# Half-height convolution strips, raised to the other 64 partitions by ScalarE

## The chip, the cores and the metric

The kernel runs on one core of a Trainium2 chip. The metric is device microseconds of one execution; the profile comes from one profiled execution on that core. In profile rows PE is TensorE's matmuls, PEld its weight loads, DVE VectorE, ACT ScalarE, POOL GpSimd and SP SyncE; a q behind a name is the engine's queue, where DMAs are issued.

## The reference, cut to what matters

```python
# x [32, 64, 1024]; per batch b a length len_b and an adapter id
kernel = 2 * Re(sum_n Cs[h, n] * exp(dtA[h, n] * t))      # [64 heads, 1024], one row k_h per head
u = x * (t < len_b)
y = irfft(rfft(u, 2048) * rfft(kernel, 2048))[..., :1024]  # causal convolution along t
x = x + (y + u * D[h]) * (t < len_b)
x = x + einsum('bsi,boi->bso', x, weight[adapter_id_b])     # 1024 x 1024 weights
```

## The kernel before, in words

There are two stages. The first convolves each of the 64 heads with its row; the second, the adapter stage, multiplies the result by the adapters' weights, one slot of two batches at a time.

The 64 heads are worked in NG = 8 groups of GH = 8, each of four pairs of heads (k = 0 to 3). The convolution of one head is a product with a Toeplitz matrix. Its 128-row band, the strip, lies in `strips[:, k, e, :]`, e being the head of the pair: row p holds the head's row shifted right by p elements, 1024 words on each of 128 partitions, 512 KB. Each 32-bit word holds two float16 parts, the high part of the value and the rest. The matmuls read a strip as 128x128 blocks of one part or the other.

For each group a ring of work goes through all engines:

- VectorE makes `phase` (`angles`), ScalarE its sine (`sines`), VectorE the product with the magnitudes (`factors`). ScalarE then swaps the two halves of the partitions into `swapped` (`exchange`, L550 and L551, two copies of 64 partitions x 256), GpSimd makes `left` of it (`left_factor`, L458, L463, L466), and TensorE makes the group's rows (`k_rows_made`, L1063). VectorE scales them, ScalarE rounds to the high part (`k_high`, L558), VectorE subtracts (`k_low`, L775), and ScalarE issues the store to `k_row` in DRAM (`store_k`, L562).
- SyncE waits for that store and issues `copy_rows` (L325), a DRAM-to-DRAM copy that puts 32 copies of each row into `k_padded`, 1152 KB for a group. A row of strips then starts at its own offset in one of these copies.
- SyncE issues two strips per pair (`load_strips`, L335), once the copy has landed and the pair's bank has been through the convolution of the group before. Its order for a group g of 1 to 6 is: strips of pairs 0 and 1 of g, the copy of g + 1, strips of pairs 2 and 3 of g. In group 0 all strips come ahead of the copy of group 1. Behind groups 2 and 5 stands a 1 MB load of weights each.
- ScalarE also sums |x| of a group (`sum_x`, L573, four ACTIVATEs of 128 x 512 with their accumulator reads) and rounds x to float16 (`x_high`, L582), which waits for the convolution of two groups before.
- TensorE runs, for a group g of 1 to 5: pairs 0 and 1 of g, the rows of g + 2, pair 2, the sum for x of g + 2, pair 3. `convolve` (L1080) is 48 matmuls of a pair: 2 heads, 8 blocks, 3 products of parts. VectorE masks the result (L814) and GpSimd adds it to `z` (L473).

ScalarE's order in the loop over g (4 to 7) is `sines(g)`, `x_high(g-1)`, `exchange(g)`, `sum_x(g)`, `k_high(g)`, `store_k(g)`. The orders are written out by hand, and an engine takes its instructions in that order, waits included.

The adapter stage (L1141) runs 48 matmuls of float32 parts per slot, once all convolutions have gone into the first slot's inputs. Its stores (L388, L390) write the 64 partitions of one batch of `o_tile` each.

Of the kernel before, what the change touches and what calls it, by code (L numbers as in the profile page):

```python
# [26 lines left out]
def ssm_conv_then_adapter_kernel(nc, x_in, control_in, params_in, w_in, out):  # L27
# [11 lines left out]
    ALU = mybir.AluOpType  # L39
# [3 lines left out]
    P = 128  # L43
# [9 lines left out]
    KROW = L + P  # L53
    COPIES = 32
    RUN = P // COPIES
    Q = 4
    CQ = NB // Q
    SLOTS = (B + NA) // 2
# [19 lines left out]
    with ctx:  # L78
        def sem(name):
            return ctx.enter_context(nc.semaphore(name))  # L80
# [145 lines left out]
        k_rows = k_row[:, P:KROW].rearrange("(g h) (a b) -> g a h b", g=NG, a=S)  # L226
        k_dram = nc.dram_tensor("k_padded", [H, COPIES, KROW], f32, kind="Internal")

        def strip_source(h):

            return bass.AP(tensor=k_dram, offset=h * COPIES * KROW + P, ap=[[KROW - RUN, COPIES], [-1, RUN], [1, L]])


        params_loaded = sem("params_loaded")
# [24 lines left out]
        k_stored, k_copied = sem("k_stored"), sem("k_copied")  # L259
        zeros_ready, zeros_stored = sem("zeros_ready"), sem("zeros_stored")  # L260
        strip_in = [[sem(f"strip_in{k}_{e}") for e in range(2)] for k in range(NPAIR)]
        conv_done = sem("conv_done")
        masked = sem("masked")
        added, added_last = sem("added"), sem("added_last")
# [43 lines left out]
        @block.sync  # L308
        def _(sp):
            sp.dma_start(params, params_in).then_inc(params_loaded, 16)  # L310
            sp.dma_start(control, control_in).then_inc(control_loaded, 16)

            for g in range(NG):
                sp.dma_start(z_group[:, g, :], x_in[g]).then_inc(x_arrived[g % 2], 16)
                if g > 0:

                    sp.wait_ge(x_arrived[(g - 1) % 2], 16 * ((g - 1) // 2 + 1))
                    sp.sem_inc(x_loaded, 1)
            sp.wait_ge(x_arrived[(NG - 1) % 2], 16 * (NG // 2))
            sp.sem_inc(x_loaded, 1)  # L320

            def copy_rows(g):

                sp.wait_ge(k_stored, 16 * (g + 1))
                sp.dma_start(k_dram[g * GH:(g + 1) * GH].rearrange("h q n -> q h n"),  # L325
                             k_row[g * GH:(g + 1) * GH].unsqueeze(0).to_broadcast([COPIES, GH, KROW])
                             ).then_inc(k_copied, 16)

            def load_strips(g, k):

                if g > 0:

                    sp.wait_ge(conv_done, (g - 1) * NPAIR + k + 1)
                for e in range(2):
                    sp.dma_start(strips[:, k, e, :], strip_source(g * GH + 2 * k + e)).then_inc(strip_in[k][e], 16)  # L335

            def load_weights(s, adapter, q):
                if not (isinstance(s, int) and s == 0):

                    sp.wait_ge(w_lo_ready, Q * (s - 1) + q + 1)  # L340
                sp.dma_start(raw(s, q).rearrange("p c n -> p (c n)"),
                             w_in[bass.ds(adapter, 1), q].rearrange("o p n -> (o p) n")
                             ).then_inc(raw_in[q], 16)

            sp.wait_ge(zeros_stored, 16)
            copy_rows(0)
            for g in range(NG - 1):

                sp.wait_ge(k_copied, 16 * (g + 1))
                for k in range(NPAIR):  # L350
                    load_strips(g, k)
                    if k == (NPAIR - 1 if g == 0 else 1):
                        copy_rows(g + 1)
                if g in EARLY_QUARTERS:
                    if g == EARLY_QUARTERS[0]:
                        sp.wait_ge(least_ready, 1)
                        first_adapter = sp.value_load(least_adapter[0:1, 0:1], min_val=0, max_val=NA - 1)
                    load_weights(0, first_adapter, EARLY_QUARTERS.index(g))

            sp.wait_ge(k_copied, 16 * NG)  # L360
            for k in range(NPAIR):
                load_strips(NG - 1, k)

            sp.wait_ge(table_ready, 1)
            for q in (2, 3):
                load_weights(0, first_adapter, q)

            def weights_ahead(s):

                first = field(sp, s, F_FIRST, 1)  # L370
                adapter = field(sp, s, F_ADAPTER, NA - 1)
                with sp.If(first == 1):
                    for q in range(Q):
                        load_weights(s, adapter, q)
                with sp.Else():
                    for q in range(Q):

                        sp.wait_ge(raw_in[q], 16 * s)
                        sp.sem_inc(raw_in[q], 16)

            def store_slot(s, par):
                b0 = field(sp, s, F_B0, B - 1)
                b1 = field(sp, s, F_B1, B - 1)
                two = field(sp, s, F_TWO, 1)

                sp.wait_ge(out_act, s + 1)
                sp.wait_ge(out_dve, s + 1)
                sp.dma_start(out[bass.ds(b0, 1)].rearrange("o h n -> (o h) n"),  # L388
                             o_tile[0:H, par, :]).then_inc(stored[par], 16)
                sp.dma_start(out[bass.ds(b1, 1)].rearrange("o h n -> (o h) n"),  # L390
                             o_tile[H:P, par, :], cond=two == 1).then_inc(stored[par], 16)

            def slot(s, par, t):
                weights_ahead(s + 1)
                store_slot(s - 1, 1 - par)

            def finish_last(m, par):
                store_slot(m + 1, par)

                for parity, value in ((par, 16 * (m + 3 - par)), (1 - par, 16 * (m + 1 + par))):  # L400
                    sp.wait_ge(stored[parity], value)
                    sp.sem_inc(all_stored, 1)

            weights_ahead(1)
            slot_loop(sp, slot)
            last_slot(sp, finish_last)
            sp.wait_ge(all_stored, 2)
# [3 lines left out]
        def _(pool):  # L411
# [26 lines left out]
            chain.link(nc.gpsimd.affine_select(out=ident[:, :], in_=ident[:, :], compare_op=ALU.is_equal, fill=0.0,  # L438
                                               base=0, pattern=[[-1, P]], channel_multiplier=1))
            constant.link(nc.gpsimd.memset(values[:, 0:1], 1.0))  # L440

            pool.wait_ge(params_loaded, 16)
            chain.link(nc.gpsimd.memset(skip_row[:, :], 0.0))
# [72 lines left out]
        def _(act):  # L516
# [36 lines left out]
            def k_high(g):  # L553

                act.wait_ge(k_scaled_ready, g + 1)
                if not (isinstance(g, int) and g == 0):
                    act.wait_ge(k_stored, 16 * g)
                nc.scalar.copy(k_tile[:, :, :, 0], k_scaled[:, :, :]).then_inc(k_hi_ready, 1)  # L558

            def store_k(g):  # L560
                act.wait_ge(k_out, g + 1)
# [14 lines left out]
            def x_high(g):  # L576

                act.wait_ge(x_scale_ready, g + 1)
                if not (isinstance(g, int) and g < 2):
# [3 lines left out]
                                     z_group[:, bass.ds(g, 1), :].rearrange("p o n -> p (o n)"), ACT.Copy,  # L583
                                     scale=x_scale[:, bass.ds(g, 1)]).then_inc(x_hi_ready, 1)

            sines(0)
            act.wait_ge(zeros_ready, 1)
            act.dma_start(k_row[:, 0:P], mid[0:H, 0, 0, 0:P]
# [15 lines left out]
            exchange(2)  # L604

            x_high(1)
            sum_x(2)
            sines(3)
            k_high(2)
            store_k(2)  # L610
            exchange(3)
            x_high(2)
            sum_x(3)
            k_high(3)
            store_k(3)
            with act.Fori(4, NG) as g:
                sines(g)
                x_high(g - 1)
                exchange(g)
                sum_x(g)  # L620
                k_high(g)
                store_k(g)
            x_high(NG - 1)

            def split_high(s, quarters=range(Q)):
                for q in quarters:
# [47 lines left out]
                nc.scalar.copy(o_tile[:, par, 0:HALF], slot_ps[par][0][:, :]).then_inc(out_act, 1)  # L674

            split_high(0, [0, 1])
            act.wait_ge(table_ready, 1)

            first_slot = [field(act, 0, f, B - 1) for f in (F_B0, F_B1)]
# [13 lines left out]
        def _(dve):  # L693
# [76 lines left out]
            def k_low(g):  # L770

                dve.wait_ge(k_scaled_ready, g + 1)

                dve.wait_ge(k_hi_ready, g + 1)
                v.tensor_tensor(k_tile[:, :, :, 1], k_scaled[:, :, :], k_tile[:, :, :, 0], ALU.subtract  # L775
                                ).then_inc(k_out, 1)

            def powers_of_two(bound, exponent_, negated, scale, inverse, link):
# [273 lines left out]
        def _(pe):  # L1052
# [15 lines left out]
            def convolve(g, k):  # L1068

                if k == 0:  # L1070
                    pe.wait_ge(x_lo_ready, g + 1)
                if not (isinstance(g, int) and g == 0):

                    pe.wait_ge(masked, 2 * ((g - 1) * NPAIR + k + 1))
                for e in range(2):
                    pe.wait_ge(strip_in[k][e], 16 * (g + 1))
                    col = (2 * k + e) * COL
                    for d in range(NB):
                        for k_part, x_part in ((0, 0), (0, 1), (1, 0)):
                            last = mm(conv_ps[k][:, e * COL + d * B:(e + 1) * COL], strips16[:, k, e, k_part, d, :],  # L1080
                                      x16[:, bass.ds(g % 2, 1), x_part, col:col + (NB - d) * B].rearrange("p o n -> p (o n)"),
                                      start=(d == 0 and k_part == x_part), stop=(d == NB - 1 and k_part == 1))
                last.then_inc(conv_done, 1)
# [7 lines left out]
                mm(x_bound_ps, ones[:, :], x_sums, start=True, stop=True).then_inc(x_bound_summed, 1)  # L1091

            pe.wait_ge(consts, NCONST + 1)
            sum_x_bound(0)
            pe.wait_ge(bound_ready, 1)
            mm(k_bound_ps, ones[:, :], c_over_a[:, 0:H], start=True, stop=True).then_inc(k_bound_summed, 1)
# [95 lines left out]
```

## Time and profile before

| what | us |
|---|---|
| median of 3 runs (lowest to highest) | 370.63 (370.62 to 373.22) |
| the profiled execution's own time | 371.04 |
| its span, first to last instruction | 369.1 |
| TensorE matmuls busy | 314.2 (85%) |
| VectorE busy | 217.2 (59%) |
| ScalarE busy | 152.0 (41%) |
| GpSimd busy | 118.5 (32%) |
| mean granted TensorE clock | 0.958 of full |

A span is shorter than the time by what lies around the instructions, 1.9 us here. Busy shares are means over both stages. Matmuls overlap one another in the records, so a busy share of TensorE is not its peak rate. The DMA engines moved 81.54 MB, 221 GB/s on the mean; strips are 64 of the transfers, with 8.6 us from issue to landing in the median.

### The profile page before, as it was taken

What the parts mean: (1) busy time and instruction counts of PE and PEld (TensorE: products, weight loads), DVE (VectorE), ACT (ScalarE), POOL (GpSimd) and SP (SyncE); (2) the same over time, 40 slices, a digit from 0 to 9 for tenths busy, and PEclk for the clock granted to TensorE, in tenths of its full rate; (3) what the DMA queues carried; (4) which work ended last, traced back from release to release, by engine and by line L of the source; (5) the groups of instructions that cost most, each with busy time, mean ns of one, the idle gap of its engine ahead of it and who ended that gap; (6) DMA issues with size and microseconds to landing.
All of it is one profiled execution on the core that took longest, in us unless ns stands there. A gap on an engine that the chain in (4) does not pass through costs nothing.

```text
span 369.1 us, 8266 instructions
## 1 busy us (share of the span) xinstructions
PE 314.2 (85%) x2584; PEld 274.7 (74%) x2585; DVE 217.2 (59%) x361; ACT 152.0 (41%) x210; POOL 118.5 (32%) x133
## 2 busy tenths in 40 slices
PE   0055887399779869899799999999999999999993
PEld 0055787399669869899688888888888888888882
DVE  5977797658866862778722962375222592186200
ACT  1947666132615250142622642655112762174200
POOL 4022048328646492357201810370000430170000
PEclk9998699699969987999999999999999999999999
DMA  7974966999698979996028513921225904842222
GB/s 254 392 292 159 353 231 233 344 419 412 253 375 275 362 277 417 385 411 253 0 59 325 187 30 83 401 86 28 57 57 174 380 14 114 330 181 57 58 59 57
DMA packets 20550, 81.54 MB, mean 221 GB/s; under 512 B 4464, under 2 KB 4656, under 8 KB 16944
## 3 DMA queue, kind: packets, MB, share of 16 engines
q1 hardware_dynamic: 18272, 80.98, 59.3%
q10 hardware_dynamic: 2256, 0.30, 0.5%
q8 instruction: 10, 0.16, 0.2%
q14 instruction: 12, 0.10, 0.1%
HBM read 72.58 MB, written 18.64 MB: 247 GB/s over the span
## 4 chain that ended last, share of the span: by engine, by line
PE 50%; POOL 2%; DVE 1%; issue 1%; ACT 0%; DVEq 0%; ACTq 0%
PE bank L1141 50%; POOL z L473 2%; DVE mid L814 0%; DVE z_lo L990 0%; DVE z L1040 0%; DVE o_tile L1022 0%; ACT z_hi L640 0%; DVEq L990 0%; DVEq L1021 0%; ACTq L640 0%; DVEq L812 0%; ACTq L633 0%; ACTq L685 0%
## 5 line engine op out<-in xcount | busy, mean ns | idle before, releaser
L1080 PE MATMUL bank<-x,strips 128*128 (+6 forms) x1536 | 110.4, 235 | 15.8 <-DMA strips<-k_padded 14.4
L1080 PEld LDWEIGHTS bank<-x,strips 128*128 128x128 f16 x1536 | 104.6, 102 | 21.4 <-issue 15.6
L1141 PE MATMUL bank<-w_hi,z_hi 128*128 128x512 f32 x272 | 83.9, 389 | 2.0 <-DVE z_lo L990 2.0
L1141 PE MATMUL bank<-w_hi,z_lo 128*128 128x512 f32 x272 | 83.8, 389 | 0.0
L1141 PE MATMUL bank<-w_lo,z_hi 128*128 128x512 f32 x272 | 83.7, 389 | 0.0
L492 POOL TENSOR_TENSOR w_raw<-w_raw,ident 128x128 f32<-128x128 f32 x36 | 38.5, 1091 | 117.3 <-DMA w_raw<-in_w 110.3
L473 POOL TENSOR_TENSOR z<-z,mid 128x512 f32 (+1 forms) x31 | 53.9, 1748 | 52.5 <-DVE mid L814 52.4
L1141 PEld LDWEIGHTS bank<-w_hi,z_hi 128*128 128x128 f32 x272 | 51.0, 188 | 13.0 <-issue 2.4
L1141 PEld LDWEIGHTS bank<-w_hi,z_lo 128*128 128x128 f32 x272 | 51.0, 188 | 10.6
L1141 PEld LDWEIGHTS bank<-w_lo,z_hi 128*128 128x128 f32 x272 | 51.1, 188 | 10.6
L990 DVE TENSOR_TENSOR z_lo<-z,z_hi 128x512 fp32r<-128x512 f32 (+2 forms) x36 | 36.1, 1045 | 37.2 <-ACT z_hi L640 37.2
L640 ACT CAST z_hi<-z 128x512 fp32r (+2 forms) x36 | 36.9, 1075 | 25.0 <-issue 8.9
L985 DVE TENSOR_TENSOR w_lo<-w_raw,w_hi 128x2048 fp32r<-128x2048 f32 x18 | 43.3, 2451 | 5.7 <-ACT w_hi L635 5.7
L658 ACT COPY o_tile<-bank 128x512 f32<-128x512 f32 x16 | 9.4, 585 | 75.0 <-PE bank L1141 75.0
L635 ACT CAST w_hi<-w_raw 128x2048 fp32r<-128x2048 f32 x18 | 34.2, 1914 | 13.2 <-POOLq L508 5.8
L1005 DVE COPY o_tile<-bank 128x512 f32<-128x512 f32 x16 | 11.0, 688 | 47.9 <-PE bank L1141 47.9
L814 DVE SCALAR_TENSOR_TENSOR mid<-bank,small,mask 128x256 f32<-128x256 f32 x64 | 27.8, 476 | 9.6 <-PE bank L1080 6.0
L582 ACT ACTIVATE x<-z,small 128x2048 f16<-128x2048 f32 (+1 forms) x8 | 16.0, 2003 | 25.5 <-PE bank L1080 22.0
L801 DVE SCALAR_TENSOR_TENSOR x<-z,small,x 128x2048 f16<-128x2048 f32 (+1 forms) x8 | 20.5, 2561 | 1.2 <-ACT x L582 1.2
L573 ACT ACTIVATE magnitude<-z 128x512 f32<-128x512 f32 (+1 forms) x32 | 19.7, 617 | 0.1
L1091 PE MATMUL bank<-small,ones 128*128 128x4 f32 x16 | 3.1, 265 | 19.1 <-ACT magnitude L573 19.1
L1091 PEld LDWEIGHTS bank<-small,ones 128*128 128x128 f32 x16 | 2.6, 204 | 18.7 <-issue 18.7
(166 smaller groups left out, 191.4 us busy)
## 6 DMA issues: line engine op xcount, KB each, us to landing
strips<-k_padded SPq DMA_DIRECT2D x64, 512.0 KB, 8.6
w_raw<-in_w SPq DMA_DIRECT2D x18, 1024.0 KB, 8.5
k_padded<-k_row SPq DMA_DIRECT2D x8, 1152.0 KB, 6.3
out<-o_tile SPq DMA_DIRECT2D x34, 256.0 KB
z<-in_x SPq DMA_DIRECT2D x8, 1024.0 KB, 5.4
w_raw_early<-in_w SPq DMA_DIRECT2D x2, 1024.0 KB, 10.1
k_row<-k_tile ACTq DMA_DIRECT2D x8, 32.0 KB, 6.8
small<-in_params SPq DMA_DIRECT2D x1, 192.0 KB, 2.4
```

Of the source, the lines that this page charges most:

```text
L473: nc.gpsimd.tensor_tensor(z_pair[:, bass.ds(n, 1)].rearrange("p o e n -> p (o e n)"), z_pair[:, bass.ds(n, 1)].rearrange("p o e n -> p (o ...
L492: nc.gpsimd.tensor_tensor(diagonal, diagonal, ident[:, :], ALU.add).then_inc(diag_ready, 1)
L573: nc.scalar.activation(magnitude[:, k, :], z_pair[:, bass.ds(g * NPAIR + k, 1)].rearrange("p o e n -> p (o e n)"), ACT.Abs, accum_out=x_su ...
L582: nc.scalar.activation(x16[:, bass.ds(g % 2, 1), 0, :].rearrange("p o n -> p (o n)"), z_group[:, bass.ds(g, 1), :].rearrange("p o n -> p ( ...
L635: nc.scalar.copy(w_hi[:, cs, :].rearrange("p c n -> p (c n)"), raw(s, q).rearrange("p c n -> p (c n)")).then_inc(w_hi_ready, 1)
L640: nc.scalar.copy(z_hi[:, par, :, j * H + channels.start:j * H + channels.stop], z_hcb[:, :, channels, bass.ds(b[j], 1)].rearrange("p c h o ...
L801: v.scalar_tensor_tensor(buffer[:, 1, :], z_group[:, bass.ds(g, 1), :].rearrange("p o n -> p (o n)"), x_scale[:, bass.ds(g, 1)], buffer[:, ...
L814: v.scalar_tensor_tensor(mid[:, k % 2, e, :], conv_ps[k][:, e * COL:(e + 1) * COL], xk_inverse[:, bass.ds(2 * n + e, 1)], mask[:, :, :].re ...
L985: v.tensor_tensor(w_lo[:, cs, :], raw(s, q), w_hi[:, cs, :].bitcast(f32), ALU.subtract).then_inc(w_lo_ready, 1)
L990: v.tensor_tensor(z_lo[:, par, :, j * H + channels.start:j * H + channels.stop], z_hcb[:, :, channels, bass.ds(b[j], 1)].rearrange("p c h ...
L1080: last = mm(conv_ps[k][:, e * COL + d * B:(e + 1) * COL], strips16[:, k, e, k_part, d, :], x16[:, bass.ds(g % 2, 1), x_part, col:col + (NB ...
L1141: last = mm(slot_ps[par][half][:, :], left_[:, par, c, :], right[:, c, half * HALF:(half + 1) * HALF], start=(c == 0 and left_ is z_hi and ...
```

## The change

For pairs 2 and 3 (`RAISED`) a strip is loaded to partitions 0 to 63 only, 256 KB. Row p + 64 of a strip is row p shifted right by 64 words, so ScalarE copies `strips[0:64, k, :, 0:960]` to `strips[64:128, k, :, 64:1024]`, both heads of a pair in one instruction; the first 64 words of the upper rows are zero and are set once by GpSimd. `raise_strips(g, k)` waits for both strips of the pair; `convolve` of such a pair waits for it. The float16 high part moves to the upper half of the word. Pairs 0 and 1 are loaded as before.

```diff
+    RAISED = (2, 3)
...
-            return bass.AP(tensor=k_dram, offset=h * COPIES * KROW + P, ap=[[KROW - RUN, COPIES], [-1, RUN], [1, L]])
+            return bass.AP(tensor=k_dram, offset=h * COPIES * KROW + P, ap=[[KROW - RUN, rows // RUN], [-1, RUN], [1, L]])
...
+                rows = N if k in RAISED else P
                 for e in range(2):
-                    sp.dma_start(strips[:, k, e, :], strip_source(g * GH + 2 * k + e)).then_inc(strip_in[k][e], 16)
+                    sp.dma_start(strips[0:rows, k, e, :], strip_source(g * GH + 2 * k + e, rows)
+                                 ).then_inc(strip_in[k][e], 16)
...
+            nc.gpsimd.memset(strips[N:P, RAISED[0]:RAISED[-1] + 1, :, 0:N], 0.0).then_inc(margin_ready, 1)
+            pool.wait_ge(margin_ready, 1)
...
-                nc.scalar.copy(k_tile[:, :, :, 0], k_scaled[:, :, :]).then_inc(k_hi_ready, 1)
+                nc.scalar.copy(k_tile[:, :, :, 1], k_scaled[:, :, :]).then_inc(k_hi_ready, 1)
...
+            def raise_strips(g, k):
+
+                for e in range(2):
+                    act.wait_ge(strip_in[k][e], 16 * (g + 1))
+                nc.scalar.copy(strips[N:P, k, :, N:L], strips[0:N, k, :, 0:L - N]).then_inc(raised, 1)
...
             x_high(1)
+            raise_strips(0, 2)
+            raise_strips(0, 3)
             sum_x(2)
...
             x_high(2)
+            raise_strips(1, 2)
+            raise_strips(1, 3)
             sum_x(3)
             k_high(3)
             store_k(3)
             with act.Fori(4, NG) as g:
                 sines(g)
                 x_high(g - 1)
+                raise_strips(g - 2, 2)
                 exchange(g)
+                raise_strips(g - 2, 3)
                 sum_x(g)
                 k_high(g)
                 store_k(g)
             x_high(NG - 1)
+            raise_strips(NG - 2, 2)
+            raise_strips(NG - 2, 3)
...
             split_high(0, [0, 1])
+            raise_strips(NG - 1, 2)
+            raise_strips(NG - 1, 3)
...
-                v.tensor_tensor(k_tile[:, :, :, 1], k_scaled[:, :, :], k_tile[:, :, :, 0], ALU.subtract
+                v.tensor_tensor(k_tile[:, :, :, 0], k_scaled[:, :, :], k_tile[:, :, :, 1], ALU.subtract
...
+                if k in RAISED:
+
+                    pe.wait_ge(raised, len(RAISED) * g + RAISED.index(k) + 1)
...
-                            last = mm(conv_ps[k][:, e * COL + d * B:(e + 1) * COL], strips16[:, k, e, k_part, d, :],
+                            last = mm(conv_ps[k][:, e * COL + d * B:(e + 1) * COL], strips16[:, k, e, 1 - k_part, d, :],
...
+            pe.wait_ge(margin_ready, 1)
             sum_x_bound(0)
```

## Rows read from the trace of the kernel before

**Rows 1.** The chain of waits in order of time: start, length, what.

```profile
178.23 185.25 PE bank L1141 x816
```

**Rows 2.** Waits of TensorE, whole span: us in total, times, longest.

```profile
PE bank L1080 <- DMA strips<-k_padded: 14.4, 9, 5.8
PE bank L1063 <- POOL left L466: 9.1, 4, 3.4
```

**Rows 3.** Timeline of TensorE, 30 to 180 us: start us, us, instruction.

```profile
71.08 5.03 PE L1080 MATMUL bank<-x,strips 128*128 x48 [5.77 <-DMA strips<-k_padded]
...
119.19 0.69 PE L1063 MATMUL bank<-factor,left 128*32 128x32 f32 x16
...
121.18 3.23 PE L1080 MATMUL bank<-x,strips 128*128 x48 [1.25 <-DMA strips<-k_padded]
...
157.96 15.45 PE L1080 MATMUL bank<-x,strips 128*128 128x256 f16 x240
```

**Rows 4.** Windows: stretch; us; busy us of PE, PEld, DVE, ACT, POOL; clock; DMA.

```profile
core 0: us, PE busy (x) PEld busy (x) DVE busy (x) ACT busy (x) POOL busy (x), PEclk, DMA share, GB/s
...
104.30:108.30 4.00, 3.82 (x29) 3.25 (x30) 3.86 (x6) 0.00 (x0) 1.72 (x1) 0.50 1.03 419
191.60:192.60 1.00, 1.00 (x6) 0.84 (x5) 0.00 (x0) 1.00 (x2) 0.00 (x0) 1.00 1.05 221
```

**Rows 5.** Timeline of SyncE's queue, 30 to 180 us: its transfers.

```profile
63.30 8.32 SPq L335 DMA_DIRECT2D strips<-k_padded  x8
74.58 0.60 SPq L325 DMA_DIRECT2D k_padded<-k_row  x1
...
95.60 0.60 SPq L325 DMA_DIRECT2D k_padded<-k_row  x1
...
145.52 0.61 SPq L325 DMA_DIRECT2D k_padded<-k_row  x1
```

**Rows 6.** Timeline of ScalarE, 20 to 180 us.

```profile
66.93 0.32 ACTq L562 DMA_DIRECT2D k_row<-k_tile  x1
...
96.80 0.41 ACT L550 COPY swapped<-factor 64x256 f32<-64x256 f32 x1
...
97.66 0.63 ACT L573 ACTIVATE magnitude<-z 128x512 f32 x1
...
100.03 0.19 ACT L573 ACTIVATION_READ_ACCUMULATOR magnitude<-z 128x1 f32 x1
103.14 0.48 ACT L558 CAST k_tile<-k_scaled 32x256 f16<-32x256 f32 x1 [2.92 <-DVE k_scaled L766]
104.49 0.33 ACTq L562 DMA_DIRECT2D k_row<-k_tile  x1
```

**Rows 7.** Two single transfers: SyncE's timeline, then DMA issues (last: us to landing).

```profile
96.25 0.61 SPq L335 DMA_DIRECT2D strips<-k_padded  x1
strips<-k_padded SPq DMA_DIRECT2D x1, 512.0 KB, 8.0
...
98.21 0.62 SPq L335 DMA_DIRECT2D strips<-k_padded  x1
strips<-k_padded SPq DMA_DIRECT2D x1, 512.0 KB, 9.9
```

**Rows 8.** ScalarE's groups of instructions by form: busy us, mean ns of one.

```profile
L635 ACT CAST w_hi<-w_raw 128x2048 fp32r<-128x2048 f32 x18 | 34.2, 1914 | 13.2 <-POOLq L508 5.8 <-POOL w_raw L492 5.4 <-PE bank L1141 1.8
...
L551 ACT COPY swapped<-factor 64x256 f32<-64x256 f32 x8 | 3.2, 404 | 0.2
```

**Rows 9.** Instructions on `left`: ns min/median/max, first and last start.

```profile
L466 POOL TENSOR_TENSOR left<-left,swapped x8: 721/728/2650, 22.9 to 134.6; 128x256 f32<-128x256 f32 x8
```

**Rows 10.** DMA issues at 63.30, 104.49 and 26.91 us (last: us to landing).

```profile
strips<-k_padded SPq DMA_DIRECT2D x1, 512.0 KB, 7.5
...
k_row<-k_tile ACTq DMA_DIRECT2D x1, 32.0 KB, 7.4
...
k_row<-k_tile ACTq DMA_DIRECT2D x1, 32.0 KB, 1.6
```

More of the change, by code:

```diff
@@ L227, in ssm_conv_then_adapter_kernel, with strip_source @@
         k_dram = nc.dram_tensor("k_padded", [H, COPIES, KROW], f32, kind="Internal")
-        def strip_source(h):
-            return bass.AP(tensor=k_dram, offset=h * COPIES * KROW + P, ap=[[KROW - RUN, COPIES], [-1, RUN], [1, L]])
+        def strip_source(h, rows):
+            return bass.AP(tensor=k_dram, offset=h * COPIES * KROW + P, ap=[[KROW - RUN, rows // RUN], [-1, RUN], [1, L]])
         params_loaded = sem("params_loaded")
@@ L261, in ssm_conv_then_adapter_kernel @@
         strip_in = [[sem(f"strip_in{k}_{e}") for e in range(2)] for k in range(NPAIR)]
+        margin_ready, raised = sem("margin_ready"), sem("raised")
         conv_done = sem("conv_done")
```

## The prediction

> **What bounds the kernel now.** I read the chain of waits first. Its last and longest piece is the adapter stage, 185.25 us of uninterrupted matmuls from 178.23 us on [rows 1]: that half is TensorE alone, the change does not touch it, and whatever the first half gains or loses moves it as a block. So the question is only when the convolutions end. The list of TensorE's waits comes second: in the first half it lost 14.4 us to strips not landed and 9.1 us to `left` from GpSimd [rows 2]. TensorE's own timeline gives the work: 48 matmuls of one pair take 3.23 us, but 5.03 us after an idle stretch of 5.8 us [rows 3]; in a stretch that likewise follows a wait, 104.3 to 108.3 us, the granted clock is 0.50, the level of 1.2 GHz, where it is 1.00, 2.4 GHz, inside a long run of matmuls [rows 4]. Four pairs are 12.9 us, with the k row (0.69 us [rows 3]) and the sums some 14 us per group. But the groups do not come every 14 us. SyncE issues the copy of group 4 to `k_padded` at 95.60 and that of group 7 at 145.52 [rows 5]; two more lie between them, so a group takes (145.52 - 95.60) / 3 = 16.6 us. TensorE has 2.6 us of slack per group. The reader should see a loop through four queues: ScalarE stores the k row of group g; when it has landed SyncE issues the copy; behind that copy in the same queue stand the strips of pairs 2 and 3 of group g-1; TensorE makes the next k row; ScalarE stores it. Today the store of g+1 does not depend on the landing of the strips of g-1.
>
> **Part 1, the added wait (the term that decides).** In the loop, `raise_strips(g-2, 2)` stands on ScalarE ahead of `exchange(g)`, and `raise_strips(g-2, 3)` ahead of `sum_x(g)`, `k_high(g)` and `store_k(g)`. Queued behind the first wait are the exchange, hence GpSimd's `left`, hence TensorE's k rows, which TensorE runs before `convolve(g-2, 2)`; behind both is the store. And the strips waited for were issued by SyncE only after the copy of group g-1, which waited for `store_k(g-1)`. So store, copy, strips, raise, store becomes one closed chain. Before, ScalarE did the exchange of group 5 at 96.80 [rows 6], while the strips of pair 2 of group 3 were issued at 96.25 and landed 8.0 us later, at 104.25, and the last of the four, issued at 98.21, 9.9 us later, at 108.1 [rows 7]. Between them is 3.86 / 3 = 1.29 us per strip, so both strips of pair 2 were there at 105.5, 8.7 us after ScalarE needed them out of the way.
>
> **Part 2, the copy.** It moves 64 partitions x 1920 words. Rows of the same engine: 64 x 256 in 404 ns, 128 x 2048 in 1914 ns [rows 8]; that is 0.84 ns per element on 190 ns, so 1.81 us, and I use 1.82. Bounds are this 1.8 and, at the rate per element of the small row, 1920 / 256 x 0.404 = 3.0 us. Sixteen of these are 29 us of ScalarE, which is idle much of the time; only the ones in the chain cost.
>
> **Part 3, the halved transfer.** 32 strips fall from 512 to 256 KB. Bounds: half of 1.29 us, and no saving at all. The trace has one sort of transfer that touches only 64 partitions, the stores of `o_tile`. In the stretch 191.6 to 192.6 us such a store kept all 16 engines busy (share 1.05) and moved 221 GB/s; strips on 128 partitions at the same share (1.03) moved 419 GB/s [rows 4]. Half the partitions, half the rate, the same time. It is the other direction, but the nearest row, so I take 1.29 us per raised strip, no saving. The Trainium skill (SBUF — State Buffer, section Door 1: The DMA port swizzle) says that partitions 0 to 63 reach only 8 of the 16 ports, so a 64-partition tile gets half of the bandwidth; by that rule, the trace agrees for stores, and no run yet shows a load. The result without the rule is the second rival below.
>
> **The loop after the change.** Let K(g) be the time of the issue of the copy of group g. Pair 2's strips of g-1 are there at 105.5 - 95.6 = 9.9 us, pair 3's at 108.1 - 95.6 = 12.5 us [rows 5, 7]. Raise of pair 2 ends at 9.9 + 0.1 + 1.82 = 11.8; exchange, 2 x 0.41 us [rows 6], 12.7; raise of pair 3, 14.5; `sum_x`, 97.66 to 100.22 = 2.56 us [rows 6], 17.1; from `k_high` at 103.14 to the store's issue at 104.49 is 1.35 us [rows 6], 18.5. GpSimd's part from 12.7 on (0.73 us for the last of its two operations, 2.65 at worst [rows 9]) and the k row's matmuls fit under the 4.4 us of raise and `sum_x`; if both of its operations took the 2.65 us, some 2 us would stick out. The store's landing was 7.4 us in a queue full of strips but 1.6 us in an empty one [rows 10]; at 18.5 us the strips of the next two pairs (12.5 + 4 x 1.29 = 17.7) are through, so 1.6 us. K(g+1) = K(g) + 20.1, less 0.1 or so since copies meet less traffic: **20.0 us against 16.6**.
>
> **The start.** Group 0's pairs are raised with little loss, because all its strips are issued ahead of the next copy: TensorE waits about 1.4 us and then has to wait for group 1's strips anyway. Then `raise_strips(1, 2)` comes up on ScalarE ahead of `sum_x(3)` and of the store of group 3, which before was issued at 66.93 [rows 6]; but pair 2 of group 1 is issued at 63.30 and there at 63.30 + 7.5 + 1.3 = 72.1 [rows 5, 10]; pair 3 at 74.7. Raises end at 74.0 and 76.6, `sum_x(3)` at 79.1, store issued at 80.5, landed about 82.1. K(3) moves from 74.58 [rows 5] to 82.1. K(4): 20.0 later, but a 1 MB load of weights (2 x 1.29 us) stands ahead of four strips, which end at 20.3, so 102.4 against 95.60. K(5) = 122.4, K(6) = 142.4, K(7) = 162.8 (weights again) against 145.52: **17.3 us late**.
>
> **The tail.** Before, TensorE's last 240 matmuls took 15.45 us and ended at 173.4 [rows 3], 27.9 us after K(7). After: strips 10.2 us, raise 1.9 us, then six pairs at 15.45 / 5 = 3.09 us and the table's 0.4 us, 31.0 us in all. 162.8 + 31.0 = 193.8, so 20.4 us later. The raises of group 7 find their strips early enough to hide under the four pairs before them; the rest to the adapter stage (masks, sums, split) is what it was, 4.8 us.
>
> **Costed at nothing.** The margin's memset runs on GpSimd in the first microseconds, ahead of a long idle time; without that cover under 1 us. Swapping the halves of a word changes neither form nor length of `k_high`, `k_low` or a weight load. Shorter descriptors on SyncE hide under the transfers.
>
> **Sum.** The profiled execution took 371.04 us for a span of 369.1, so 371.0 + 20.4 = 391.4; the median of the runs, 370.63, is 0.4 us below it. I predict 391 us.
>
> **Rivals.** (a) *Forecast*, closed chain with strips of unchanged duration: 65%. (b) *Closed chain, but a raised strip takes half the time.* For it: half the bytes; against it: [rows 4], though these are stores. Pair 2 is there at 8.6, pair 3 at 9.9; then ScalarE alone sets the pace: 10.5, 11.4, 13.2, 15.8, 17.1, 18.7 us per group. K(3) = 80.0, K(7) = 154.8, tail 29.6 us, end at 184.4: 382 us. 18%. (c) *The chain is longer than the rows say*: `k_low` stands on VectorE behind a mask that waits for GpSimd's sum, which stands behind `left`; 1 to 2 us more in each of 5 groups, and the clock down to 1.2 GHz in the tail (5.03 for 3.23 us): 398 us, with slower copies 402. 9%. (d) *Faster.* The shorter strips empty the queue in front of the k row's store (7.4 us at present), and the landing, not ScalarE, was the slow part: 2.6 us less ahead of each of 5 stores is 13 us, of the 14.4 us of [rows 2], 358 to 365 us. It decides only if ScalarE finds its strips landed; it reached that point 8.7 us too early, and halving four strips brings 1.3 us to the pair it waits for. 3%. (e) *No change*: the waits of ScalarE disappear in TensorE's waits. That needs less than the 2.6 us of slack added per group; I get 2.1 in (b) and 3.4 in (a), and the start alone costs 5. 5%.
>
> **Range and chances.** About 1% (3.7 us) is what a measurement of this kernel can tell from no change. (a) by itself spans 386 to 397; (b) and the lower part of (c) carry it to 379 and 400. Slower by over 1%: a, b, c and the slow edge of e, 0.93; within 1%, 0.04; faster, 0.03.
>
> **What would show it.** ScalarE's waits for strips: about 5 to 9 us at `raise_strips` of pair 2 in every group from 1 on; copies to `k_padded` 20 us apart; the adapter stage still 185 us; 64-partition strips 1.3 us apart at under 230 GB/s. Wrong would be: copies under 18 us apart, or strips 0.65 us apart. I am most exposed in part 3 and in the store's landing of 1.6 us.

## The result, and the profile after

The changed kernel takes 387.9 us in the median (387.49 to 388.66), the ratio to the kernel before is 1.044 (95% interval 1.039 to 1.048, and so for the ratios below). The profiled execution took 387.83 us for a span of 385.9 us, 16.8 us more than that of before.

The chain of waits of the changed kernel, in order of time, has the adapter stage as its longest piece as before, the same 185.2 us [rows 1]; only its start moved, from 178.23 to 195.02 us. All of the 16.8 us were lost ahead of it.

```profile
195.02 185.24 PE bank L1167 x816
```

TensorE's waits (us in total, times, longest) changed their name. The 14.4 us for strips became 1.9; those for `left` rose from 9.1 to 24.3 us [rows 2], and 8.6 us are for ScalarE's copy. The strips are still what is late: `left` waits for `exchange`, which stands behind the raise. These waits are 34.8 us where they were 23.5, so 11.3 us of the 16.8. Most of the rest is longer matmuls: TensorE is busy 5.2 us longer (319.4 us for 314.2) with the same 2584 of them, at a mean granted clock of 0.929 where it was 0.958.

```profile
PE bank L1085 <- POOL left L472: 24.3, 6, 5.6
...
PE bank L1105 <- ACT strips L596: 8.6, 2, 7.8
...
PE bank L1105 <- DMA strips<-k_padded: 1.9, 2, 1.5
```

SyncE's queue, the copies to `k_padded` of groups 3 to 7 (start, length, operation). Where [rows 5] had 74.58, 95.60 and 145.52, there are 82.08, 101.36 and 158.85; a group takes (158.85 - 101.36) / 3 = 19.2 us.

```profile
82.08 0.61 SPq L327 DMA_DIRECT2D k_padded<-k_row  x1
...
101.36 0.61 SPq L327 DMA_DIRECT2D k_padded<-k_row  x1
...
120.67 0.61 SPq L327 DMA_DIRECT2D k_padded<-k_row  x1
...
139.93 0.61 SPq L327 DMA_DIRECT2D k_padded<-k_row  x1
...
158.85 0.61 SPq L327 DMA_DIRECT2D k_padded<-k_row  x1
```

ScalarE's timeline, in which L596 is the raise, L556 and L557 the exchange, L579 `sum_x`, L564 `k_high` and L568 the store. This is the loop of the forecast, one turn of it, beginning with the copy at 101.36: 8.95 us later, with the strips just in, the raise, then exchange, raise, sum, rounding, store at 119.08, 17.7 us after the copy. In [rows 6] the exchange began at 96.80, just after the first strip of that pair had been issued (96.25 [rows 7]) and 7.4 us before it landed.

```profile
110.31 1.79 ACT L596 COPY strips<-strips 64x1920 f32<-64x1920 f32 x1 [3.85 <-DMA strips<-k_padded]
112.12 0.40 ACT L556 COPY swapped<-factor 64x256 f32<-64x256 f32 x1
...
112.86 1.78 ACT L596 COPY strips<-strips 64x1920 f32<-64x1920 f32 x1
114.67 0.63 ACT L579 ACTIVATE magnitude<-z 128x512 f32 x1
...
117.13 0.47 ACT L564 CAST k_tile<-k_scaled 32x256 f16<-32x256 f32 x1
119.08 0.33 ACTq L568 DMA_DIRECT2D k_row<-k_tile  x1
```

TensorE's timeline of the same turn and of the tail: TensorE idles 4.4 us ahead of the k row's matmuls; `convolve` of pair 2 then takes 5.15 us for 48 matmuls, the granted clock being 0.50 (the level of 1.2 GHz) from 115.8 to 119.5 us and 0.98 from 119.8 on. [rows 3] had 3.23 and, behind its longest wait, 5.03; the tail's last 240 matmuls take 15.45 us, as before, and end at 190.6.

```profile
114.68 1.06 PE L1085 MATMUL bank<-factor,left 128*32 128x32 f32 x16 [4.43 <-POOL left L472]
...
115.73 5.15 PE L1105 MATMUL bank<-x,strips 128*128 x48
...
170.06 4.82 PE L1105 MATMUL bank<-x,strips 128*128 128x256 f16 x48 [1.91 <-DVE mid L836]
...
175.12 15.45 PE L1105 MATMUL bank<-x,strips 128*128 128x256 f16 x240
```

The transfers: first a stretch in which only 64-partition strips are moved (columns as in [rows 4], the last two DMA share and GB/s), then two single issues, a strip of pair 2 and a store of k (last number: us to landing). The 64-partition strips keep the engines busy (1.02) at 229 GB/s, where those of 128 had 419. The store lands in 1.6 us where it took 7.4 [rows 10]: the last strip had landed at 117.54, before it was issued.

```profile
109.00:112.60 3.60, 1.24 (x22) 1.14 (x19) 1.66 (x1) 2.25 (x3) 0.00 (x0) 1.00 1.02 229
```

```profile
strips<-k_padded SPq DMA_DIRECT2D x1, 256.0 KB, 6.9
...
k_row<-k_tile ACTq DMA_DIRECT2D x1, 32.0 KB, 1.6
```

The raise itself, from ScalarE's groups by form and its waits: 1790 ns each, 28.5 us of work and 35.1 us of waiting for strips in front of it.

```profile
L596 ACT COPY strips<-strips 64x1920 f32<-64x1920 f32 x16 | 28.5, 1790 | 35.2 <-DMA strips<-k_padded 35.1
...
ACT strips L596 <- DMA strips<-k_padded: 35.1, 10, 10.2
```

### The profile page after: what moved, and what is told of

Read it like the earlier page. It is cut to its first block, busy times and chain, and to the rows that moved or that the text cites. A ratio compares the mean times of both kernels' runs of the same rounds, so it can differ in the third digit from the quotient of the medians.

```text
span 385.9 us, 8315 instructions
## 1 busy us (share of the span) xinstructions
PE 319.4 (83%) x2584; PEld 279.1 (72%) x2585; DVE 213.7 (55%) x361; ACT 179.7 (47%) x226; POOL 101.8 (26%) x134
## 4 chain that ended last, share of the span: by engine, by line
PE 48%; POOL 2%; DVE 1%; issue 0%; ACT 0%; DVEq 0%; ACTq 0%
PE bank L1167 48%; POOL z L479 2%; DVE z_lo L1012 0%; DVE mid L836 0%; DVE z L1062 0%; DVE o_tile L1044 0%; ACT z_hi L660 0%; DVEq L1012 0%; DVEq L1043 0%; ACTq L660 0%; DVEq L834 0%; ACTq L653 0%; ACTq L707 0%
## 5 line engine op out<-in xcount | busy, mean ns | idle before, releaser
L1105 PE MATMUL bank<-x,strips 128*128 (+6 forms) x1536 | 113.6, 239 | 12.4 <-ACT strips L596 8.6
L1105 PEld LDWEIGHTS bank<-x,strips 128*128 128x128 f16 x1536 | 106.9, 104 | 18.8 <-issue 10.1
L498 POOL TENSOR_TENSOR w_raw<-w_raw,ident 128x128 f32<-128x128 f32 x36 | 32.7, 929 | 123.2 <-DMA w_raw<-in_w 115.2
L479 POOL TENSOR_TENSOR z<-z,mid 128x512 f32 (+1 forms) x31 | 46.8, 1521 | 62.0 <-DVE mid L836 62.0
L596 ACT COPY strips<-strips 64x1920 f32<-64x1920 f32 x16 | 28.5, 1790 | 35.2 <-DMA strips<-k_padded 35.1
L660 ACT CAST z_hi<-z 128x512 fp32r (+2 forms) x36 | 36.9, 1075 | 17.0 <-issue 10.8
L1085 PE MATMUL bank<-factor,left 128*32 128x32 f32 x128 | 8.1, 237 | 24.3 <-POOL left L472 24.3
L1085 PEld LDWEIGHTS bank<-factor,left 128*32 128x32 f32 x128 | 7.1, 150 | 25.2 <-issue 18.5
L579 ACT ACTIVATE magnitude<-z 128x512 f32<-128x512 f32 (+1 forms) x32 | 19.7, 617 | 0.2
```

Of the source, the lines that this page charges most:

```text
L479: nc.gpsimd.tensor_tensor(z_pair[:, bass.ds(n, 1)].rearrange("p o e n -> p (o e n)"), z_pair[:, bass.ds(n, 1)].rearrange("p o e n -> p (o ...
L498: nc.gpsimd.tensor_tensor(diagonal, diagonal, ident[:, :], ALU.add).then_inc(diag_ready, 1)
L579: nc.scalar.activation(magnitude[:, k, :], z_pair[:, bass.ds(g * NPAIR + k, 1)].rearrange("p o e n -> p (o e n)"), ACT.Abs, accum_out=x_su ...
L596: nc.scalar.copy(strips[N:P, k, :, N:L], strips[0:N, k, :, 0:L - N]).then_inc(raised, 1)
L660: nc.scalar.copy(z_hi[:, par, :, j * H + channels.start:j * H + channels.stop], z_hcb[:, :, channels, bass.ds(b[j], 1)].rearrange("p c h o ...
```

## The experiments

**Does the 64-partition load save anything in the changed kernel?** The loads go back to full height, raise and waits stay.

```diff
-                rows = N if k in RAISED else P
+                rows = P
```

> The changed kernel, but pairs 2 and 3 load all 128 partitions again (512 KB a strip), and ScalarE still copies and TensorE still waits for it. If the 64-partition load saves no DMA time, as the forecast took: strips of these pairs stay 1.25 to 1.3 us apart, the copies to k_padded stay 19 to 20 us apart, 388 to 392 us. If the 64-partition load did save time in the changed kernel: strips farther apart here, and over 394 us.

391.9 us, ratio 1.053 (1.046 to 1.060), the copies of groups 4 and 7 in SyncE's queue:

```profile
102.33 0.60 SPq L327 DMA_DIRECT2D k_padded<-k_row  x1
...
162.80 0.61 SPq L327 DMA_DIRECT2D k_padded<-k_row  x1
```

They stand (162.80 - 102.33) / 3 = 20.2 us apart. The strips themselves land mostly 1.2 to 1.3 us apart, at full height as at half. Even so the halved loads did save something, 1.0 us of a turn of 20.2 and 4.0 us by the copy of group 7, so "saves no DMA time" was too strong. That is most of the 1.3 us a turn (20.0 against 18.7) that rival (b) had priced for strips of half the duration. The saving lies ahead of the raise: it begins 8.95 us behind the copy's issue in the changed kernel and 9.99 us here (112.32 - 102.33), because both strips of pair 2 land earlier behind the copy. Copy and waits cost 20.2 - 16.6 = 3.6 us a turn, and the halved loads pay back 1.0 of them.

**The transfer alone.** `raise_strips` and TensorE's wait for it are emptied, so the upper half of these strips is left out of the products.

```diff
-                nc.scalar.copy(strips[N:P, k, :, N:L], strips[0:N, k, :, 0:L - N]).then_inc(raised, 1)
+                pass
```

> The transfer alone: 64-partition loads, no copy by ScalarE and no wait for it (the upper 64 partitions of these strips stay zero, so the result leaves out half of the products). Forecast's theory (a 64-partition transfer takes as long as one of 128): 369 to 371 us, strips of pairs 2 and 3 about 1.25 us apart. Rival (half the bytes, half the time, and the queue empties sooner): 360 to 366 us, strips 0.65 us apart.

372.2 us, ratio 1.001 (0.998 to 1.005), strips mostly 1.2 to 1.3 us apart. Part of the time is the experiment's own: it clears the whole upper half once, and the first copy to `k_padded` came at 30.95 instead of 28.79 us (see the end). The clean pair of runs, also without raise and wait, left group 0 at full height and needed no such clearing; in one the 64 rows go to partitions 0 to 63, in its twin to 32 to 95:

```diff
-                rows = N if k in RAISED else P
+                rows = N if k in RAISED and g > 0 else P
...
-                    sp.dma_start(strips[0:rows, k, e, :], strip_source(g * GH + 2 * k + e, rows)
+                    first = 0 if rows == P else S      # the twin alone: partitions 32 to 95
+                    sp.dma_start(strips[first:first + rows, k, e, :], strip_source(g * GH + 2 * k + e, rows, first)
```

> The twin of the run on partitions 32 to 95, with the 64 rows on partitions 0 to 63; group 0 loads all 128, no raise (the upper rows keep those of group 0, so the products of them are wrong). Strips 1.25 us apart and 369 to 371 us; with the start as before, it says what the 64-partition transfer alone brings.

> From group 1 on, pairs 2 and 3 load 64 rows to partitions 32 to 95, 256 KB a strip; no raise and no wait for it (the other rows keep those of group 0, so the products of them are wrong). If it is the side of partition 64 on which rows lie that sets a transfer's time: strips 0.65 us apart, 363 to 366 us, like the half-width strips. If it is their number: 1.25 us apart, 369 to 371 us, like the run beside it.

Partitions 0 to 63: 369.6 us, 0.995 (0.991 to 0.998). Partitions 32 to 95, the same number of rows and bytes: 367.3 us, 0.990 (0.986 to 0.994); the strips came as the first theory has them, but the time fell short of its 363 to 366 us. Their stretches with only such strips in flight, each kernel's row by itself, the one on 0 to 63 first:

```profile
102.60:105.80 3.20, 3.17 (x28) 2.83 (x29) 3.15 (x6) 0.49 (x1) 3.16 (x3) 0.59 1.02 225
```

```profile
101.70:103.00 1.30, 1.30 (x17) 1.25 (x15) 1.00 (x3) 0.48 (x1) 1.30 (x2) 0.82 1.00 359
```

225 against 359 GB/s with the engines equally busy (1.02 and 1.00). Two issues of each show the spacing. On 0 to 63, the strip issued at 95.31 landed after 7.1 us (102.4), and the last two of the four, issued from 96.61 on, took 8.6 in the median: the delay grows from strip to strip, by 0.6 us or so on top of the 0.65 between issues. On 32 to 95 it stays 7.0, so the strips land as fast as SyncE issues them, 0.65 us apart.

```profile
95.31 0.62 SPq L338 DMA_DIRECT2D strips<-k_padded  x1
...
strips<-k_padded SPq DMA_DIRECT2D x1, 256.0 KB, 7.1
...
96.61 1.24 SPq L338 DMA_DIRECT2D strips<-k_padded  x2
...
strips<-k_padded SPq DMA_DIRECT2D x2, 256.0 KB, 8.6
```

```profile
94.47 0.61 SPq L339 DMA_DIRECT2D strips<-k_padded  x1
...
strips<-k_padded SPq DMA_DIRECT2D x1, 256.0 KB, 7.0
...
95.76 1.26 SPq L339 DMA_DIRECT2D strips<-k_padded  x2
...
strips<-k_padded SPq DMA_DIRECT2D x2, 256.0 KB, 7.0
```

So what counts is not how many rows a transfer has but whether they lie on both sides of partition 64 or on one (partitions 64 to 127 alone were not run). The Trainium skill (SBUF — State Buffer, section Door 1: The DMA port swizzle) has the halves 0 to 63 and 64 to 127 on different ports; for loads the runs now agree with it, 229 and 225 GB/s on one half, 359 to 419 over both.

**The same bytes on all partitions.** 512 words of each of 128 rows; the other 512 are left out of the products.

```diff
-                    sp.dma_start(strips[0:rows, k, e, :], ...
+                    sp.dma_start(strips[:, k, e, 0:width], strip_source(g * GH + 2 * k + e, width)     # width = L // 2
```

> The same 256 KB a strip for pairs 2 and 3, but as 512 words on all 128 partitions; no copy by ScalarE, no wait for it (the other 512 words stay zero, so the result leaves out these products). If the partitions that a transfer reaches set its time: strips about 0.65 us apart, where the run with 64 partitions has 1.25, and 360 to 368 us. If the count of rows or the issue by SyncE (0.6 us each) sets it: 1.2 us apart and the time of that run.

364.6 us, ratio 0.982 (0.977 to 0.988), and the strips behind the copy of group 4 landed 0.64 to 0.67 us apart. So really halving pairs 2 and 3 is worth 7 us if raising them were free; the run on partitions 32 to 95, which leaves group 0 whole, showed 4.6. What else parts these two was not settled.

**The waits without the copying.** ScalarE copies 4 words a row and head.

```diff
-                nc.scalar.copy(strips[N:P, k, :, N:L], strips[0:N, k, :, 0:L - N]).then_inc(raised, 1)
+                nc.scalar.copy(strips[N:P, k, :, N:N + 4], strips[0:N, k, :, 0:4]).then_inc(raised, 1)
```

> The changed kernel with every wait in its place, but ScalarE copies 4 words instead of 960 a row and head, some 0.1 us instead of 1.79 (the rest of the upper strips stays zero, so the result leaves out these products). If the wait in ScalarE's queue is most of the cost: per group only 2 x 1.7 us of copies go, and part of that is refilled because pair 3 lands 2.5 us behind pair 2, so copies to k_padded 16.5 to 17.5 us apart and 374 to 380 us, still slower than before. If ScalarE's copying time is all of the cost: 369 to 372 us.

383.1 us, ratio 1.031 (1.027 to 1.036), above what I expected; some 2.2 us of it are this run's clearing again. SyncE's queue shows the rest, and below it the first copy of the kernel before:

```profile
30.97 0.72 SPq L327 DMA_DIRECT2D k_padded<-k_row  x1
...
84.40 0.61 SPq L327 DMA_DIRECT2D k_padded<-k_row  x1
...
157.35 0.61 SPq L327 DMA_DIRECT2D k_padded<-k_row  x1
```

```profile
28.59 0.72 SPq L325 DMA_DIRECT2D k_padded<-k_row  x1
```

From the first copy to the last are 126.38 us; it is 130.06 in the changed kernel (28.79 to 158.85) and 116.93 in the one before (28.59 to 145.52). Of 13.1 us added, 9.45 are there with the waits alone, and the copying adds 3.68. That is less than the two times 1.79 us that it takes in each turn: without it ScalarE waits for pair 3's strips instead, 1.3 to 1.5 us a turn.

**Where the raise stands in ScalarE's order.** Three kernels with the whole change differ only in that; each line is the loop's order, and the raises of group 1, ahead of the loop, move with it.

```diff
 changed kernel   sines x_high raise(2) exchange raise(3) sum_x k_high store_k
 behind store_k   sines x_high exchange sum_x k_high store_k raise(2) raise(3)
 between          sines x_high exchange sum_x raise(2) k_high store_k raise(3)
```

> The whole change, but from group 1 on ScalarE raises both pairs behind store_k instead of ahead of exchange and sum_x. If the closed chain store, copy, strips, raise, store is the cost: copies to k_padded 16 to 17.5 us apart again, and 372 to 377 us (a raise still delays pair 2 by some 3 us against 2.6 us of slack). If ScalarE's 28 us of copies or the halved transfers are the cost, whatever the order: 383 to 388 us.

390.4 us, ratio 1.049 (1.041 to 1.057): worse than the changed kernel, and my expectation was wrong. Pair 2's strips of the turn had landed at 105.4 us, 8.7 us ahead of their raise, so the first chain was open. TensorE's and then ScalarE's timeline (L1085 the k row, L1105 `convolve`, L596 the raises):

```profile
109.90 0.69 PE L1085 MATMUL bank<-factor,left 128*32 128x32 f32 x16
...
116.04 5.09 PE L1105 MATMUL bank<-x,strips 128*128 x48 [5.41 <-ACT strips L596]
```

```profile
111.31 0.48 ACT L564 CAST k_tile<-k_scaled 32x256 f16<-32x256 f32 x1 [1.68 <-DVE k_scaled L788]
113.62 0.33 ACTq L568 DMA_DIRECT2D k_row<-k_tile  x1
114.11 3.49 ACT L596 COPY strips<-strips 64x1920 f32<-64x1920 f32 x2 [2.32 <-DVE k_tile L797]
```

Now the raise waits for the k row: `convolve` of pair 2 stands right behind that row's matmuls on TensorE, and the raise right behind the same row's rounding and store on ScalarE. TensorE idles the whole way from row to raise, 5.4 us a group, and `convolve` of pair 2 takes 5.09 us for 3.23, at a granted clock of 0.61 (116.1 to 121.1 us). From one k row's matmuls to the next are 130.46 - 109.90 = 20.6 us, with TensorE busy all the rest of it. There are two loops, and the raise must miss both.

> The whole change; from group 1 on the raise of pair 2 stands between sum_x and k_high, that of pair 3 behind store_k. Theory of the two loops (ahead of exchange, the raise delays the k row; behind store_k, the k row delays the raise): between them each has its slack, so copies to k_padded 16.5 to 17.5 us apart and 372 to 378 us. Rival (TensorE has no slack for any raise, wherever it stands): 383 us or more.

380.4 us, ratio 1.025 (1.021 to 1.030), between the theory and its rival. The copies of groups 4 to 6 stand as close as before; group 3's comes 5.1 us late, at 79.69 instead of 74.58, and of that 1.9 us are left at group 6's (131.30 for 129.37):

```profile
79.69 0.61 SPq L327 DMA_DIRECT2D k_padded<-k_row  x1
...
98.72 0.61 SPq L327 DMA_DIRECT2D k_padded<-k_row  x1
...
114.89 0.61 SPq L327 DMA_DIRECT2D k_padded<-k_row  x1
...
131.30 0.61 SPq L327 DMA_DIRECT2D k_padded<-k_row  x1
...
150.28 0.61 SPq L327 DMA_DIRECT2D k_padded<-k_row  x1
```

The last step, 19.0 us, is that of the weights' 1 MB load; before, the like step was 16.2. For group 1 alone both raises then went behind `store_k(3)`:

> The raise between sum_x and k_high for pair 2 and behind store_k for pair 3 in the loop, but for group 1 both behind store_k(3). Theory: the run with the raise between them lost 5 us once, because the raise of group 1 held back store_k(3), and nothing more per group; without that K(3) is near 75 and the time 375 to 378 us. Rival: the loss is TensorE's, group by group: 380 us as there.

376.8 us, ratio 1.015 (1.009 to 1.022), and the copy of group 3 at 74.91: the start was 3.6 us of it. Of the 5 us that are left, 1.7 are the copy of group 7 (147.2 for 145.52). The rest lies in the tail, 32.0 us from that copy to TensorE's end against 27.9: pair 2 there still waits 4.65 us for its raise and then takes 5.31 us. No run took these apart.

**A raise in idle time, rows on both sides.** Pair 0 of groups 2 to 6, loaded to partitions 32 to 95 with 1056 words a row, two copies; every product is computed.

```diff
+                    if k == 0 and FIRST_RAISED <= g < NG - 1:
+                        sp.dma_start(strips[S:S + N, k, e, :], middle_source(h)).then_inc(strip_in[k][e], 16)
...
+                nc.scalar.copy(strips[0:S, 0, :, 0:L], strips[S:2 * S, 0, :, S:WIDE]).then_inc(raised, 1)
+                nc.scalar.copy(strips[3 * S:P, 0, :, S:L], strips[2 * S:3 * S, 0, :, 0:L - S]).then_inc(raised, 1)
...
                 sines(g)
+                raise_strips(g - 2)
```

> Another pair and other rows: in groups 2 to 6 pair 0 alone is loaded as 64 rows on partitions 32 to 95 (1056 words each), and ScalarE makes rows 0 to 31 and 96 to 127 of it by two copies behind sines, where it idled. The whole reference is computed. If a raise is free where its engine idles and the strips are not yet due, and rows on both sides of partition 64 do halve the transfer: two strips 0.65 us apart, copies to k_padded some 1 us closer, 365 to 369 us, the first version faster than the kernel before. Rival (any raise costs more than the DMA time it saves): 372 us or more.

378.9 us, ratio 1.019 (1.013 to 1.025), against expectation, though the pair's strips did mostly land 0.65 us apart. ScalarE's timeline: `sines` (L553) itself waited 4.6 us, and the first copy (L602) began after it, at 93.82, while the strips had landed at 91.3; TensorE went on at 97.86.

```profile
93.08 0.72 ACT L553 ACTIVATE sine<-phase,small 128x512 f32<-128x512 f32 x1 [4.61 <-DVE phase L743]
93.82 1.90 ACT L602 COPY strips<-strips 32x2048 f32<-32x2048 f32 x1
95.74 1.84 ACT L603 COPY strips<-strips 32x1984 f32<-32x1984 f32 x1
```

```profile
97.86 7.91 PE L1106 MATMUL bank<-x,strips 128*128 x96 [4.54 <-ACT strips L603]
```

With the two lines exchanged:

> The run that raises pair 0 alone, with the two copies ahead of sines instead of behind it: behind it they began at 93.8 us, 2.5 us after the strips had landed (91.3), and TensorE idled 4 to 4.5 us in each group. If that place is the cost: the stall falls to some 2 us, which the slack of a group hides, and 369 to 373 us, level with the kernel before. If a raise costs wherever it stands in ScalarE's order: 376 us or more.

371.3 us, ratio 0.998 (0.995 to 1.002): level with the kernel before, as expected. TensorE still waited 10.8 us for the copies, up to 4.0 at a time. No version that computes everything beat the kernel before. What the loads of one pair save and what its raise costs seem to cancel here; no run took the two apart.

## Why the prediction was right

It forecast 391 us, in a range of 379 to 400; 387.9 came, by the mechanism that it named: the waits in ScalarE's queue alone make 9.45 of the 13.1 us that the copies to `k_padded` lost. By its own steps:

- *The start.* K(3), the copy of group 3, was to be at 82.1 and is at 82.08; the wait of ScalarE for group 1 is the longest of all, 10.2 us.
- *The closed chain.* Forecast 20.0 us a turn, measured 19.2. Two of its terms were mis-sized, with opposite signs. Pair 2's strips were ready 8.95 us after the copy's issue, not 10.0; from `k_high` to the store's issue it took 1.95 us, not 1.35. In the second, VectorE's `k_low` took 1.21 us where it had taken 0.51, beside a GpSimd sum; no run tests whether that sum is why. Raise (1.79), exchange, sum (2.46) and the store's landing (1.6) were as costed. K(7) was to be 17.3 us late and is 13.3.
- *Part 3, no saving from half the height.* Spacing and rate are as forecast (229 GB/s), but "no saving" is not: pair 2's strips come about 1 us earlier behind the copy. With full loads and everything else alike a turn is 20.2 us and K(7) is at 162.80, where the forecast had 20.0 and 162.8. So the forecast's sum fits the kernel without the halved loads, and the saving that it left out is the 4 us by which K(7) came early. Why the spacing stays and only this first delay shrinks was not settled.
- *The tail.* 31.7 us from K(7) to TensorE's end against 31.0. Two errors partly cancel: the raise ended 11.1 us behind the copy, not 12.1, and `convolve` of pair 2 took 4.82 us, not 3.09, at a granted clock of 0.64 (170.1 to 174.8 us), a loss that I had only in rival (c).
- *Costed at nothing.* The margin's memset took 0.31 us and hid. Of the 28.5 us of copying, taking it away gives back 3.7. The forecast had two copies, 3.6 us, in each turn; they are in the chain, but a wait for pair 3's strips stands behind most of that time.
- *Rivals.* (b), half the time per strip, fell as a mechanism with the window row above, but K(7), at 158.85, lies halfway between its 154.8 and the forecast's 162.8. (d) and (e) fell with copies 19 us apart. The store's landing did fall from 6.8 to 1.7 us in the median, as (d) said, and it did not help, because ScalarE issued it late.
- *The signs.* Copies, adapter stage and strips were near what I had said; ScalarE's waits at pair 2's raise were not: 3.1 to 4.0 us in groups 2 to 6, where I had 5 to 9. It idled another 3.7 to 4.5 us of each turn before that, in front of `sines`, waiting for the phase.

What I did get wrong, in the experiments, is the remedy: I expected that moving the raise behind the store would leave 1 to 6 us of the loss. That left out that TensorE's own order ties the raised pair to the next k row.

## What to carry to other kernels

An instruction put ahead of others on an in-order engine costs what everything behind it loses; follow that loss through the other queues until it either ends in slack or comes back to the wait itself, and do it for each place you might move it to, since another place can close another loop. A transfer to half of the partitions is half of the bytes, but on partitions 0 to 63 the strips still landed 1.27 us apart; on 32 to 95 it was 0.65. Before saving bytes for a copy on an engine, run the savings alone: here they were worth 1.0 us a turn against 3.6 for copy and wait.

## What the runs showed of the hardware

Two experiments began with a GpSimd memset of 64 x 4096 words instead of 64 x 256, in a stretch where GpSimd idles anyway, and the first copy to `k_padded` came 2.2 us later than in the changed kernel (30.95 and 30.97 us, where no other run has more than 29.9). GpSimd's and VectorE's timelines of one of them, and VectorE's of the kernel before for the same instruction:

```profile
5.70 3.51 POOL L445 MEMSET strips<- 64x4096 f32 x1
```

```profile
6.68 2.61 DVE L732 TENSOR_SCALAR scratch<-scratch 128x128 int32<-128x128 int32 x1
```

```profile
6.71 0.23 DVE L710 TENSOR_SCALAR scratch<-scratch 128x128 int32<-128x128 int32 x1
```

A TENSOR_SCALAR of 128 x 128 took 2.61 us instead of 0.23 and ended when the memset did, at 9.2 us; the SCALAR_TENSOR_TENSORs ahead of it, the last of them beside the same memset, had their usual length. The run with 512 words on all partitions shows it once more: its memset of 128 x 2048 words took 1.81 us and ended at 7.48, and the same TENSOR_SCALAR took 0.91 us and ended at 7.56. The Trainium skill (SBUF — State Buffer, section Who interferes with whom) calls this a lock of the port pair that GpSimd and VectorE share, held for a whole instruction and taken on VectorE by some operations only. These rows fit it; the changed kernel's own memset is over at 5.93 us, before that instruction starts.
